# GpSimd's order of work in an attention unit: the norm's power and q's scaling go between and behind the last two masks

## The edit

In a unit GpSimd takes the power for the next unit between the third and the fourth mask, and scales the next unit's q directly behind the fourth mask; before, both stood behind the weight splits and the second sum of y. The two small operations that made mean plus epsilon are gone: the buffer of squares has a 129th column per head, written once with 128 times epsilon, so that the sum of 129 columns goes straight into the power. The factor that this leaves out, and the constant of the softcap, go into the factor that ScalarE applies to k.

```diff
--- before.py
+++ after.py
@@ -32,7 +32,7 @@
 KM = M // P
 CAP = 50.0
 RMS_EPS, LN_EPS = 1e-6, 1e-5
-CAP_SCALE = DH ** -0.5 / CAP
+SCORE_SCALE = DH ** 0.5 / CAP
 MAGIC = float(0x5F3759DF)
 HI, LO = 0, 1
 LOW = 64
@@ -74,11 +74,9 @@
         wo_raw = sb("wo_raw", [P, G, D])
         wo_hl = sb("wo_hl", [P, 2, G, D], F32R)
         qk = sb("qk", [P, 4, GW])
-        squares = sb("squares", [P, 2, GW])
+        squares = sb("squares", [P, 2, G, DH + 1])
         ss = sb("ss", [P, 2, 4, G])
-        nx = sb("nx", [P, 4, G])
         mhalf = sb("mhalf", [P, 4, G])
-        msc = sb("msc", [P, 2, 4, G])
         rs = sb("rs", [P, 2, 4, G])
         qT = sb("qT", [P, G, T])
         kT = sb("kT", [P, G, T])
@@ -167,7 +165,7 @@
         s_whi, s_split = sem("w_high"), [sem(f"w_split{x}") for x in range(3)]
         s_proj, s_copied, s_raised, s_squared, s_stat, s_scaled = (sem(n) for n in (
             "projected", "proj_copied", "raised", "squared", "norm_factors", "q_scaled"))
-        s_nx, s_mhalf = sem("mean_squares"), sem("exponents_made")
+        s_eps, s_mhalf = sem("eps_columns"), sem("exponents_made")
         s_turned, s_evac, s_yadd, s_scores, s_tanh, s_exp, s_masked = (sem(n) for n in (
             "turned", "turn_copied", "y_added", "scored", "tanh_done", "exp_done", "masked"))
         s_pv, s_rz, s_onorm = sem("pv_done"), sem("z_inverted"), sem("o_normed")
@@ -553,7 +551,8 @@
                 else:
                     if not (isinstance(U, int) and U == 0 and f < 2):
                         act.wait_ge(s_squared, U * 4 + (f - 1))
-                    act.activation(squares[:, f % 2, :], proj[f % 2][:, :], ACT.Square).then_inc(s_raised, 1)
+                    act.activation(squares[:, f % 2, :, 0:DH], proj[f % 2][:, :].rearrange("p (h d) -> p h d", h=G),
+                                   ACT.Square).then_inc(s_raised, 1)
                     act.activation(qk[:, f, :], proj[f % 2][:, :], ACT.Copy).then_inc(s_copied, 1)
 
 
@@ -844,8 +843,7 @@
                 if x_ == 0 and not (isinstance(U, int) and U < 2):
                     dve.wait_ge(s_stat, U - 1)
                 dve.wait_ge(s_raised, U * 4 + (x_ + 1))
-                dve.tensor_reduce(ss[:, par, x_, :], squares[:, x_ % 2, :].rearrange("p (h d) -> p h d", h=G),
-                                  mybir.AxisListType.X, ALU.add).then_inc(s_squared, 1)
+                dve.tensor_reduce(ss[:, par, x_, :], squares[:, x_ % 2], mybir.AxisListType.X, ALU.add).then_inc(s_squared, 1)
 
             def chain_steps(x, y, t, first, final, s, at):
 
@@ -1119,7 +1117,7 @@
                 beside(early)
                 if splits and u == B - 1:
                     dve.wait_ge(s_evac, U * EVACS + FIRST)
-                    dve.tensor_scalar(f_cur[:, :], f_s[:, ds(i * G + G, G)], 1.0, None, ALU.mult).then_inc(s_fcur, 1)
+                    dve.tensor_scalar(f_cur[:, :], f_s[:, ds(i * G + G, G)], SCORE_SCALE, None, ALU.mult).then_inc(s_fcur, 1)
                 scan_out(U, 0)
                 if u == 0:
 
@@ -1187,8 +1185,9 @@
                     add_y()
 
             dve.wait_ge(s_fac, 3)
-            dve.tensor_scalar(f_cur[:, :], f_s[:, 0:G], 1.0, None, ALU.mult).then_inc(s_fcur, 1)
+            dve.tensor_scalar(f_cur[:, :], f_s[:, 0:G], SCORE_SCALE, None, ALU.mult).then_inc(s_fcur, 1)
             d0, d1 = make_delta(0), make_delta(1)
+            dve.wait_ge(s_eps, 1)
             squares_of(0, 0, 0)
             split_xdbl(0)
             split_xdbl(1)
@@ -1324,9 +1323,7 @@
         def _(pool):
             pool.memset(ident[:, :], 0.0)
             pool.memset(causal[:, :], 1.0)
-            for x_, c2 in ((0, CAP_SCALE ** 2), (1, 1.0)):
-                pool.memset(msc[:, 0, x_::2, :], 1.0 / (DH * c2))
-                pool.memset(msc[:, 1, x_::2, :], RMS_EPS / c2)
+            pool.memset(squares[:, :, :, DH:DH + 1], DH * RMS_EPS).then_inc(s_eps, 1)
             pool.memset(mhalf[:, :, :], -0.5).then_inc(s_mhalf, 1)
             pool.memset(v_s[:, :, :, :, DH:DH + 1], 1.0).then_inc(s_ones, 1)
             pool.wait_ge(s_ones, 1)
@@ -1339,11 +1336,7 @@
             def norm_factors(U, par):
 
                 pool.wait_ge(s_squared, U * 4 + 4)
-                pool.tensor_tensor(nx[:, :, :], ss[:, par], msc[:, 0], ALU.mult).then_inc(s_nx, 1)
-                pool.wait_ge(s_nx, U * 2 + 1)
-                pool.tensor_tensor(nx[:, :, :], nx[:, :, :], msc[:, 1], ALU.add).then_inc(s_nx, 1)
-                pool.wait_ge(s_nx, U * 2 + 2)
-                pool.tensor_tensor(rs[:, par], nx[:, :, :], mhalf[:, :, :], ALU.pow).then_inc(s_stat, 1)
+                pool.tensor_tensor(rs[:, par], ss[:, par], mhalf[:, :, :], ALU.pow).then_inc(s_stat, 1)
 
             def scale_q(U, par, t):
 
@@ -1422,7 +1415,12 @@
                 mask(U, 2)
                 if splits and u == B - 2:
                     split_low(i + 1, K)
+                if more:
+                    norm_factors(U + 1, (u + 1) % 2)
                 mask(U, 3)
+                if more:
+                    scale_q(U + 1, (u + 1) % 2, 0)
+                    scale_q(U + 1, (u + 1) % 2, 1)
                 if u == 0:
                     pool.wait_ge(s_wohi, i + 1)
                     pool.tensor_tensor(wo_hl[:, LO], wo_raw[:, :, :], wo_hl[:, HI].bitcast(F32),
@@ -1433,10 +1431,6 @@
                 if ending and u == 3:
                     low_x2(0)
                     low_expert(0, 0)
-                if more:
-                    norm_factors(U + 1, (u + 1) % 2)
-                    scale_q(U + 1, (u + 1) % 2, 0)
-                    scale_q(U + 1, (u + 1) % 2, 1)
                 if ending and u == 3:
                     gate_y(2)
                 sum_y(U, u, 2)
```

## The computation

```python
def rmsnorm(x, w):
    return x * jax.lax.rsqrt(jnp.mean(x * x, axis=-1, keepdims=True) + EPS) * w
...
q = (x @ wq.T).reshape(Bx, Tx, N_HEADS, D_HEAD).transpose(0, 2, 1, 3)   # k, v alike; 4 x 256 tokens, 16 heads of 128
q = rmsnorm(q, q_norm_w)
k = rmsnorm(k, k_norm_w)
q = apply_rope(q, rope_cos, rope_sin)
k = apply_rope(k, rope_cos, rope_sin)
scores = jnp.einsum('bhtd,bhsd->bhts', q, k) * scale
scores = LOGIT_SOFTCAP * jnp.tanh(scores / LOGIT_SOFTCAP)
scores = jnp.where(mask[None, None], -jnp.inf, scores)
attn = jax.nn.softmax(scores, axis=-1)
out = jnp.einsum('bhts,bhsd->bhtd', attn, v)
...
x = _layernorm(x + _L0_attn_ref(x, ...), axis=-1)
x = _layernorm(x + _L0_xattn_ref(ctx_1024, x, ...), axis=-1)
x = _layernorm(x + _L0_ffn_ref(x, ...), axis=-1)
```

## Where the time went without the edit

| what | before |
|---|---|
| median of 3 runs | 606.61 us |
| profiled execution | 606.23 us, span 604.5 us, mean granted TensorE clock 0.922 of full |
| PE busy (TensorE) | 521.1 us, 86% |
| DVE busy (VectorE) | 449.4 us, 74% |
| ACT busy (ScalarE) | 360.4 us, 60% |
| POOL busy (GpSimd) | 323.1 us, 53% |
| POOL power, L1346 | 47.1 us in 16, mean 2945 ns |
| POOL scaling of q, L1354 | 32.6 us in 32, mean 1040 ns |
| POOL mean of squares, L1342 and L1344 | 6.3 and 4.5 us in 16 each |
| DVE sums of squares, L847 | 43.4 us in 64, mean 679 ns |

### One profiled run, no edit

The page is one execution under the profiler, slowest core; times in us unless marked ns, Lnnn a source line. Parts: engine busy times, 40 slices in busy tenths (PEclk is TensorE's granted clock), DMA queues, the critical chain, the costliest instruction groups (busy, mean ns, idle before and its releaser), DMA issues.

```text
span 604.5 us, 9392 instructions
## 1 busy us (share of the span) xinstructions
PE 521.1 (86%) x2992; PEld 447.8 (74%) x2992; DVE 449.4 (74%) x907; ACT 360.4 (60%) x794; POOL 323.1 (53%) x259
## 2 busy tenths in 40 slices
PE   4967799899899899979989979787479999999991
PEld 1546697688788788867968869676468888888881
DVE  2849678887757887867878859798989865556557
ACT  4896677678767767848758767686224433222320
POOL 3554857777856777767768675555542022222200
PEclk9797999899989999979989979797569999999997
DMA  9100400000210000030003000000011011110002
GB/s 278 53 1 1 140 0 2 1 1 2 96 43 0 0 0 0 4 135 0 0 0 104 0 1 2 0 2 1 13 40 54 1 52 53 54 52 0 0 1 70
DMA packets 16235, 18.96 MB, mean 31 GB/s; under 512 B 2248, under 2 KB 12624, under 8 KB 16208
## 3 DMA queue, kind: packets, MB, share of 16 engines
q1 hardware_dynamic: 15104, 16.00, 8.3%
q10 hardware_dynamic: 1104, 2.62, 1.2%
HBM read 17.57 MB, written 1.05 MB: 31 GB/s over the span
## 4 chain that ended last, share of the span: by engine, by line
PE 31%; issue 28%; POOL 23%; DVE 13%; ACT 3%; DMA 1%; POOLq 1%; DVEq 0%; SPq 0%; ACTq 0%
PE bank L245 8%; PE bank L247 8%; PE bank L246 8%; POOL y_m L1368 7%; POOL pT L1359 5%; POOL whl L1372 3%; POOL qk L1354 2%; POOL rs L1346 2%; PE bank L302 1%; DVE hb L945 1%; PE bank L318 1%; DVE lt L860 1%; DVE lt L859 1%; POOL wo_hl L1428 1%; DVE bn L969 1%
## 5 line engine op out<-in xcount | busy, mean ns | idle before, releaser
L1368 POOL TENSOR_TENSOR y_m<-y_m,hb 128x512 f32<-128x512 f32 x64 | 85.1, 1330 | 66.0 <-DVE hb L950 66.0
L945 DVE TENSOR_TENSOR_SCAN hb<-dA,hb 128x512 f32<-128x512 f32 x64 | 89.3, 1395 | 2.0
L245 PE MATMUL bank<-whl,xhl 128*128 128x512 f32 x192 | 86.0, 448 | 4.1 <-POOL whl L1372 3.5
L1359 POOL TENSOR_TENSOR pT<-pT,causal 128x256 f32<-128x256 f32 x64 | 63.6, 1000 | 48.3 <-ACT pT L665 48.2
L247 PE MATMUL bank<-whl,xhl 128*128 128x512 f32 x192 | 77.7, 405 | 0.0
L246 PE MATMUL bank<-whl,xhl 128*128 128x512 f32 x192 | 77.3, 403 | 0.0
L1413 POOL TENSOR_TENSOR whl<-wraw,whl 128x1536 fp32r<-128x1536 f32 x8 | 28.0, 3499 | 84.2 <-DVE whl L1070 84.2
L939 DVE TENSOR_TENSOR hb<-du,bank 128x512 f32<-128x512 f32 x64 | 43.6, 681 | 31.0 <-PE bank L341 31.0
L302 PE MATMUL bank<-ident,qk 128*128 128x128 f32 x256 | 40.9, 298 | 29.8 <-POOL qk L1354 25.4
L673 ACT ACTIVATE dA<-delta,a_cur 128x255 f32<-128x255 f32 x128 | 59.3, 528 | 6.3 <-DVE hb L945 3.7
L767 ACT ACTIVATE dA<-bank 128x512 f32<-128x512 f32 x32 | 19.2, 598 | 69.7 <-PE bank L247 69.7
(11 more groups left out here) (173 smaller groups left out, 1524.1 us busy)
## 6 DMA issues: line engine op xcount, KB each, us to landing
wraw<-in_experts SPq DMA_DIRECT2D x8, 768.0 KB, 4.8
wraw<-in_wkqv SPq DMA_DIRECT2D x9, 512.0 KB, 6.4
wo_raw<-in_woT SPq DMA_DIRECT2D x4, 512.0 KB, 3.3
wraw<-in_wkqv ACTq DMA_DIRECT2D x3, 512.0 KB, 8.8
y_acc<-in_x SPq DMA_DIRECT2D x1, 1024.0 KB, 8.8
out<-xn SPq DMA_DIRECT2D x4, 256.0 KB, 2.2
o_s<-in_xT ACTq DMA_DIRECT2D x1, 512.0 KB, 4.1
qT<-in_xT ACTq DMA_DIRECT2D x1, 512.0 KB, 5.9
```

Source lines behind the costliest of these rows:

```text
L245: pe.matmul(dst, s[HI], m[HI], start=n == 0, stop=False)
L945: dve.tensor_tensor_scan(h, dA[:, j % 2].rearrange("p c t -> p (c t)"), h, 0.0, ALU.mult, ALU.add).then_inc(s_scan, 1)
L1359: pool.tensor_tensor(d, d, bcast(causal[:, :].rearrange("p (o t) -> p o t", o=1), [P, 2, P]), ALU.mult).then_inc(s_masked, 1)
L1368: pool.tensor_tensor(y, y, hb[:, j % 2], ALU.add).then_inc(s_ysum, 1)
```

## Expected

The prediction took TensorE, waiting 25.4 us for GpSimd's scaled q, as the engine with the least slack. Gains of 19 and 6 us made 25 us, less 5 us for reappearing waits: 587 us, range 578 to 597.

## Timing with the edit

Run time went down by 4.4%.

The changed kernel takes 580.76 us (median of 4 runs, 577.13 to 582.09) against 606.77 us for the kernel before beside it: ratio 0.956, 95% interval 0.952 to 0.961, 26.0 us less. The profiled execution took 579.8 us with a span of 578.1 us, 26.4 us shorter than before, at a mean granted clock of TensorE of 0.955 where it was 0.922.

The account below looks back on a forecast made before the run.

Parts of the forecast that it names:

- Four units u = 0: One kind of unit, four of 16: TensorE's wait for scaled q plus lost clock, 4 x 4.9 = 19 us gained.
- the stop of 3.37 us: TensorE's wait for GpSimd's scaled q in each of the four units, 3.37 us, counted as gained whole.
- the lost clock: TensorE's slower transposes behind the wait for q in the four units: about 1.5 us each to be regained.
- The two small operations that the 129th column replaces: On GpSimd, two operations per unit go, about 0.6 us with their gaps; the 129th column adds about nothing to a reduce.
- The other units: Outside the four units, about half of the remaining 12 us of TensorE's waits for q goes: 6 us.
- The deduction of 5 us: Taken off the 25 us gain for waits that reappear on VectorE or ScalarE.
- The contrary case: In split units the fourth mask, 2.9 us later, and y sum stall values product and scan: about 610 us; slower 0.04.

## Afterwards

### Why the prediction was right, and which terms were mis-sized

The attention runs in 16 units, four to a group (u = 0 to 3). The main cause of the 26 us is the one forecast: TensorE no longer stops for the scaled q (25.4 us of waits in 25 places before, none after) and no longer loses its clock behind the stops for it. 19.3 of the 26.4 us by which the span shrank lie in the four units u = 0. In the one that was read, the stop was 3.37 us and is 0.85 us, now for VectorE: 2.52 us less. From the turn of q to the next unit's first scores it took 6.66 us at a granted clock of 0.57 and takes 4.28 us at 1.00: 2.38 us less. Together this is 4.90 us, and the unit shrank by 4.88 us.

Two runs bear this out. With the old arithmetic and the new place in the four units u = 0 alone, the kernel took 593.85 us, and these units gave 16.6 us. With the kernel before changed only in that the output weights' split stood behind the scaling of q, the stop for q in the later three units u = 0 fell from about 3.4 to about 0.8 us and two of them took 23.65 us instead of 26 to 26.6, though a stop of 1.51 us for that split came in.

Step by step:

- **Four units u = 0, forecast 4 x 4.9 = 19 us.** Measured 19.3 us. The sum was right, but its two terms were not, and that they offset each other is luck: the stop of 3.37 us did not go whole (2.52 us), and the lost clock, put at about 1.5 us, was worth 2.38 us. The power did fit into GpSimd's idle time ahead of the fourth mask, and the mask still met its reader: the mask ended at 240.44, the reader began at 241.03. The forecast had left no margin there (254.1 against 254.09 us). The mask had 0.59 us to spare because it took 0.74 us and not 1.36; in the kernel before it had begun 0.39 us behind the start of a scan on VectorE.
- **The two small operations that the 129th column replaces, forecast as 0.6 us per unit on the side, in no term of the sum.** This was mis-sized. With the power and scaling back in their old place and only the column kept, the kernel took 592.83 us, 13.9 us under the kernel before; with the old arithmetic in the new place it took 592.54 us. So each part is worth about 12 us when the other is there (592.5 or 592.8 less 580.8). In the new place with the old arithmetic, units u = 3 took 24.44 us, against 22.66 with the column: the mask's reader stopped 1.90 us instead of 1.28, and behind that the granted clock was 0.58 for 4 us.
- **The other units, forecast as 6 us (half of the remaining waits for q) less 5 us for waits that come back.** Units u = 1 gave 4.3 us and u = 2 gave 5.1 us, u = 3 took 3.0 us back: 6.4 us. The deduction of 5 us is what failed. New waits did come (the values product for the mask 10.9 us instead of 3.2, the split weights 7.4 instead of 3.5), but an old one went that the forecast had not looked at: the values product's wait for VectorE fell from 11.1 to 3.4 us. That 6.4 us lies near the 6 us of the first half is in part luck too, as most of what u = 2 gave was not a wait for q.
- **Where that came from.** In the three units u = 2 that split Q's weights, this 2.4 us split on GpSimd had run beside the second scan on VectorE, which took 3.38 us instead of 1.23, and TensorE stopped 2.60 us for the division behind it; now the split meets the third scan, and no stop for VectorE is left in these units. TensorE's idle time in such a unit fell only from 2.99 to 2.48 us, because the stops for the mask (1.41 us) and the split (0.98 us) came in; its busy time fell from 22.56 to 21.28 us, at a granted clock of 1.00 instead of 0.93, and that is 1.28 of the 1.79 us. The Trainium skill, "SBUF — State Buffer", section "SBUF: two separate sides", says that a VectorE instruction with two SBUF inputs and a GpSimd instruction that reads SBUF lock each other out for a whole instruction. The trace agrees for the split: 3.38 - 1.23 = 2.15 us, about the 2.29 us that the split still ran after the scan began. It does not for the power: a scan that began 1.35 us into a power of 2.91 us took 1.23 us. The stop of 2.60 us stayed when only the column was kept, where the split and the second scan stayed together, and went with the old arithmetic in the new place; but no run took the collision alone out of the kernel before, so that it caused the stop is read from the order of the rows.
- **The contrary case, a fourth mask held up by the power.** It was real but small: u = 3 grew by 1.0 us, and in u = 2 the stop of 1.41 us was covered by what went. With the power behind the mask in the three units u = 3 the kernel took 574.57 us and the units 20.73 us.

The mechanism was right. The gain was put at 20 us instead of 26 because the column was not priced where a stop decides over the clock, and because a flat deduction stood for waits that could be looked up unit by unit.

Alone, the column gains 13.9 us and the place 14.2, which adds up to 28 us; the two together gain 26. In the units u = 0 they overlap: in the first of all units either alone takes about 3.9 us and both take 5.0; in the others 1.1 and 4.3 us make 4.8. In u = 3 they help each other: 0.6 us gained and 2.8 us lost make 1.0 us lost. What stays open is when the clock falls: equal stops were followed by different clocks (see the last section).

### What to carry to other kernels

Price a wait of TensorE with the time that it runs at the lower clock behind it, and do it unit by unit: units that look alike on the page gained very different amounts (4.9, 1.2, 1.8 and -1.0 us here). On an engine that works in order, put what the bottleneck needs into idle time, but look at what stands behind it in the same list: one and the same move gained in three kinds of unit and lost in the fourth, where the power belongs behind the mask. When instructions move on GpSimd, look again at which VectorE instructions they now run beside.

### What the runs showed of the hardware

- A scan on VectorE took 3.38 us beside a 2.37 us weight split on GpSimd, and 1.23 us alone. GpSimd is held up as well: its power took 2.91 us, and 3.84 us in a unit where it began 0.15 us behind the start of a scan. In the other order neither lost in a unit u = 0: a scan that began while the power ran took 1.23 us and the power 2.91 us.
- The granted clock fell behind some stops and not others: it fell after stops of 1.90, 2.60 and 3.37 us, and stayed at 1.00 after stops of 1.28, 1.41 and 1.44 us. The length alone does not decide: with the output weights' split behind the scaling of q, stops of about 0.8, 0.35 and 1.5 us came in each of the three later units u = 0, and two of these units stayed at 1.00 while the third fell to 0.93. The Trainium skill, "TensorE: Matmul & The Clock Gate", section "HAM oscillation — how this bites in real kernels", describes waits that throttle the array again, so that the next work starts at half clock. The stretch at 0.58 behind the 1.90 us stop is of that kind, though the waits described there are longer, and for DMA.
- A sum over 129 columns costs what one over 128 does: 682 against 679 ns.
